# Reordered stages in a two-layer transformer kernel: statistics, units, an expert and a logarithm

## What was changed

Only the order of stages, the place of one copy and the waits that follow from it change; the arithmetic stays.

- VectorE's statistics of the input (`stats_x`) move from behind the second query unit's split to behind the first half of the scaling (`scale_qk(s, 0)`), before the first unit's split.
- TensorE and ScalarE turn the units kT0 to qT1 one step of layer B's attention sooner.
- Two of the four query copies of `copy_other_pads` (rows 64 to 127) go from ScalarE to VectorE, as the new `copy_other_q`.
- The second layer of the three-layer expert (`e2b`) moves ahead of the key projection `k11`; the third (`e2c`) ahead of `turn_pads`, and their GELUs move with them.
- VectorE's logarithm of the gates moves behind the gating of the output; TensorE's turning of `y` moves ahead of the cumulative sum.
- VectorE's `swiglu_lo` moves from the end of a period to the start of the next, and the SiLU of `k01` and the low part of `e2a` move a little later.

```diff
 SPARE = [("A", "q00"), ("B", "attn_out"), ("E", "e2a"), ("B", "hT"), ("A", "q01"), ("B", "qkv0"), ("B", "qkv1"),
-         ("E", "e3a"), ("A", "q10"), ("E", "e0"), ("A", "q11"), ("E", "e2b"), ("X", "v10"), ("X", "v11")]
+         ("E", "e3a"), ("E", "e2b"), ("A", "q10"), ("E", "e0"), ("A", "q11"), ("X", "v10"), ("X", "v11")]
...
 # ScalarE
                 qturned, qslot = turned_pads(seg, "qpT")
-                for r in range(4):
+                for r in range(2):
                     rows = slice(r * SLOT, (r + 1) * SLOT)
-                    last = act.activation(qTb[rows, 1:4, r, :], qturned[rows, 1:4], ACT.Copy)
-                    if r < 3:
-                        last.then_inc(q_spread.sem, 1)
-                last.then_inc(work_freed[qslot], 1)
+                    act.activation(qTb[rows, 1:4, r, :], qturned[rows, 1:4], ACT.Copy).then_inc(q_spread.sem, 1)
...
-                tanh_kg_of("k10"), project_q("q01"), copy_qkv(0), copy_qkv(1), gelu_of("e3a", h3a), tanh_kg_of("k11"),
-                project_q("q10"), gelu_of("e0", h0), project_q("q11"), gelu_of("e2b", h2b), gelu_of("e3b", h3b),
-                ("B", copy_first_k), ("B", copy_first_q), gelu_of("e2c", h2c), ("B", fetch_exp),
-                attend_b(0, 1), ("B", copy_other_pads), attend_b(2), turn("kT", k_turned, 0), attend_b(3), turn("qT", q_turned, 0), attend_b(4),
-                turn("kT", k_turned, 1), attend_b(5), ("B", lambda s: copy_outT_b(s, 0)), turn("qT", q_turned, 1),
+                tanh_kg_of("k10"), project_q("q01"), copy_qkv(0), copy_qkv(1), gelu_of("e3a", h3a), gelu_of("e2b", h2b),
+                tanh_kg_of("k11"), project_q("q10"), gelu_of("e0", h0), project_q("q11"), gelu_of("e3b", h3b),
+                gelu_of("e2c", h2c), ("B", copy_first_k), ("B", copy_first_q), ("B", fetch_exp),
+                attend_b(0, 1), ("B", copy_other_pads), turn("kT", k_turned, 0), attend_b(2), turn("qT", q_turned, 0),
+                attend_b(3), turn("kT", k_turned, 1), attend_b(4), turn("qT", q_turned, 1), attend_b(5),
+                ("B", lambda s: copy_outT_b(s, 0)),
...
 # VectorE
+            def copy_other_q(seg):
+                bank, slot = filled(seg, "qpT")
+                qturned = bank[:].bitcast(F16).rearrange("p (j t) -> p j t", j=4)
+                for r, done in ((2, q_spread_dve.sem), (3, work_freed[slot])):
+                    rows = slice(r * SLOT, (r + 1) * SLOT)
+                    dve.wait_ge(q_spread.sem, seg.of(q_spread, 4 if r == 2 else 6))
+                    dve.tensor_copy(qTb[rows, 1:4, r, :], qturned[rows, 1:4]).then_inc(done, 1)
...
-            run(dve, silu_kg("k00"), ("B", stats_of_o), ("B", layernorm_o), ("B", stats_of_b), silu_kg("k01"),
-                ("B", layernorm_b), gelu_lo("e2a", h2a), ("B", split_hT), silu_kg("k10"),
-                ("A", lambda s: sum_qk(s, 0, "k")), ("B", root_b), gelu_lo("e3a", h3a), silu_kg("k11"), ("B", pads),
-                gelu_lo("e0", h0), gelu_lo("e2b", h2b), ("A", lambda s: sum_qk(s, 0, "q")),
+            run(dve, silu_kg("k00"), ("E", swiglu_lo), ("B", stats_of_o), ("B", layernorm_o), ("B", stats_of_b),
+                ("B", layernorm_b), silu_kg("k01"), ("B", split_hT), silu_kg("k10"), gelu_lo("e2a", h2a),
+                ("A", lambda s: sum_qk(s, 0, "k")), ("B", root_b), gelu_lo("e3a", h3a), gelu_lo("e2b", h2b),
+                silu_kg("k11"), ("B", pads), gelu_lo("e0", h0), ("A", lambda s: sum_qk(s, 0, "q")),
                 ("A", lambda s: sum_qk(s, 1, "k")), ("A", lambda s: sum_qk(s, 1, "q")), ("A", root_qk),
-                ("A", lambda s: scale_qk(s, 0)), turn("kT", k_turned, 0), ("A", lambda s: scale_qk(s, 1)),
-                turn("qT", q_turned, 0), ("B", first_norm),
-                gelu_lo("e3b", h3b), turn("kT", k_turned, 1), turn("qT", q_turned, 1), ("X", stats_x),
-                gelu_lo("e2c", h2c), turn("kT", k_turned, 2), turn("qT", q_turned, 2),
+                ("A", lambda s: scale_qk(s, 0)), ("B", copy_other_q), ("X", stats_x), turn("kT", k_turned, 0),
+                ("A", lambda s: scale_qk(s, 1)), turn("qT", q_turned, 0), ("B", first_norm), gelu_lo("e3b", h3b),
+                turn("kT", k_turned, 1), gelu_lo("e2c", h2c), turn("qT", q_turned, 1),
+                turn("kT", k_turned, 2), turn("qT", q_turned, 2),
...
-                silu_v(1), ("X", gates_log), ("A", gate_o), silu_v(2), silu_v(3), ("B", swiglu_lo), ("X", take_cum),
+                silu_v(1), ("A", gate_o), silu_v(2), ("X", gates_log), silu_v(3), ("X", take_cum),
...
 # TensorE
                     if p == 3:
+                        pe.wait_ge(q_spread_dve.sem, seg.of(q_spread_dve, 1))
                         pe.wait_ge(*used(seg, "qpT"))
...
-                taps_of("k11", 1, 4), project_a("q10"), on_x("e0", up0), project_a("q11"),
-                deeper("e2b", l2, "e2a", h2a), deeper("e3b", e3u, "e3a", h3a), ("B", turn_pads),
-                deeper("e2c", l3, "e2b", h2b),
-                attend_b(0, 1, 2), k_unit(0), attend_b(3), q_unit(0), attend_b(4), k_unit(1), attend_b(5), q_unit(1),
+                deeper("e2b", l2, "e2a", h2a), taps_of("k11", 1, 4), project_a("q10"), on_x("e0", up0),
+                project_a("q11"), deeper("e3b", e3u, "e3a", h3a), deeper("e2c", l3, "e2b", h2b), ("B", turn_pads),
+                attend_b(0, 1), k_unit(0), attend_b(2), q_unit(0), attend_b(3), k_unit(1), attend_b(4), q_unit(1), attend_b(5),
...
-                project_v(3), ("X", cumulate), ("A", turn_y))
+                project_v(3), ("A", turn_y), ("X", cumulate))
```

More of the change, by code:

```diff
@@ L320, in build @@
         q_hi, q_lo = signal("q_hi", "B", 2), signal("q_lo", "B", 1)
-        q_spread = signal("q_spread", "B", 7)
+        q_spread = signal("q_spread", "B", 6)
+        q_spread_dve = signal("q_spread_dve", "B", 1)
         k_spread = signal("k_spread", "B", 1)
@@ L536, in build @@
         V_UNITS = ["v00", "v01", "v10", "v11"]
-        LO_PARTS = ("e2a", "e3a", "e0", "e2b", "e3b", "e2c")
+        LO_PARTS = ("e2a", "e3a", "e2b", "e0", "e3b", "e2c")
         @block.gpsimd
@@ L860, in route @@
                 act.activation(ex[:], ls[:], ACT.Exp).then_inc(route_exp.sem, 1)
-            gelus = ("e2a", "e3a", "e0", "e2b", "e3b", "e2c")
+            gelus = ("e2a", "e3a", "e2b", "e0", "e3b", "e2c")
             def gelu(seg, name, dst):
@@ L1333, in swiglu_lo @@
             def swiglu_lo(seg):
-                dve.wait_ge(*used(seg, "e1b"))
-                dve.wait_ge(h1_hi.sem, seg.of(h1_hi, 1))
+                dve.wait_ge(*used(segments[seg.n - 1], "e1b"))
+                dve.wait_ge(h1_hi.sem, seg.at("E", h1_hi, 1))
                 dve.tensor_tensor(h1[:, 1].rearrange("p c t -> p (c t)"), tanh_b[:],
@@ L1626, in values_b @@
                 if p == 0:
-                    wait_used(pe, seg, ["e0", "q11", "e2b"] if "E" in seg.offset and "A" in seg.offset
-                              else ["e0", "e2b"] if "E" in seg.offset else ["q10", "q11"])
+                    wait_used(pe, seg, ["e0", "q11"] if "E" in seg.offset and "A" in seg.offset
+                              else ["e2b", "e0"] if "E" in seg.offset else ["q10", "q11"])
                     pe.wait_ge(o_copied.sem, seg.at("B", o_copied, PAIRS))
```

## What the kernel has to compute

```python
# layer A, on layernorm(x)
q, k, v = x @ Wq, short_conv(x @ Wk), short_conv(x @ Wv)      # silu inside short_conv
q, k = group_rmsnorm(q, qnw, H), group_rmsnorm(k, knw, H)
cum = cumsum(log_sigmoid(x @ Wf + bf))                        # along the tokens
attn = softmax(causal(q @ k.T * scale + cum_t - cum_s))
out = rmsnorm(attn @ v) * onw * silu(x @ Wg)
x = x + layernorm(out @ Wo)
# layer B, on layernorm(x)
h = rms(x, n1_w); q, k, v = heads(h @ wq.T), heads(h @ wk.T), heads(h @ wv.T)
x = x + mute(softmax(causal(rms(q) @ rms(k).T)) @ v @ wo.T)
xf = rms(x, n2_w); wts = top2(softmax(xf @ gate_w.T))
o0 = gelu(xf @ e0_up.T) @ e0_down.T
o1 = silu(xf @ e1_w1.T) * (xf @ e1_w2.T) @ e1_down.T
o2 = gelu(gelu(gelu(xf @ e2_l1.T) @ e2_l2.T) @ e2_l3.T) @ e2_l4.T
o3 = gelu(gelu(xf @ e3_down.T) @ e3_up.T) @ e3_out.T
x = x + mute(wts[0]*o0 + wts[1]*o1 + wts[2]*o2 + wts[3]*o3)   # then layernorm, residual
```

## Where the time went without the edit

| what | value |
|---|---|
| time, median of 3 runs | 3315.12 us (3311.33 to 3322.44) |
| time of the profiled execution | 3317.48 us |
| its span | 3315.7 us |
| TensorE matmul (PE) busy | 2703.2 us, 82% |
| VectorE (DVE) busy | 2280.5 us, 69% |
| ScalarE (ACT) busy | 1633.7 us, 49% |
| GpSimd (POOL) busy | 1073.7 us, 32% |
| mean granted TensorE clock | 0.94 of full speed |

### Its profile

One profiled execution on the slowest core, in us unless ns is written; L12 is line 12 of the kernel. 1 busy time (PEld: TensorE's weight loads), 2 busy tenths in 40 slices (PEclk: granted clock), 3 DMA queues, 4 the chain that ended last, 5 costly groups with the idle time before them and its releaser, 6 DMA issues. The chain is left out here.

```text
span 3315.7 us, 58722 instructions
## 1 busy us (share of the span) xinstructions
PE 2703.2 (82%) x21376; PEld 1814.5 (55%) x21376; DVE 2280.5 (69%) x6114; ACT 1633.7 (49%) x2944; POOL 1073.7 (32%) x1536
## 2 busy tenths in 40 slices
PE   0788888888888888888888888888888888888875
PEld 0455565555565555556565556555556555555653
DVE  5467767667776677776777766767767766777663
ACT  0245445555544555544555544555544555554443
POOL 2232333333233333233333323333323333323320
PEclk9799999999999999999999999999999999999987
DMA  3110111111011111011111101111101111101110
GB/s 109 43 43 16 34 45 41 45 45 38 14 43 45 41 45 43 14 37 45 41 45 45 32 18 45 42 44 45 37 14 44 45 41 45 43 23 28 43 41 4
DMA packets 125109, 128.35 MB, mean 39 GB/s; under 512 B 30484, under 2 KB 111768, under 8 KB 124568
## 3 DMA queue, kind: packets, MB, share of 16 engines
q1 hardware_dynamic: 100248, 74.22, 8.5%
q0 software_dynamic: 24576, 50.38, 6.0%
HBM read 18.85 MB, written 4.98 MB: 7 GB/s over the span
## 5 line engine op out<-in xcount | busy, mean ns | idle before, releaser
L773 ACT ACTIVATE probs<-scores 128x768 f32<-128x768 f32 x256 | 207.4, 810 | 326.7 <-PE scores L1523 326.7
L1521 PE MATMUL scores<-arena 128*128 128x256 f16 (+1 forms) x1024 | 249.2, 254 | 79.0 <-DMA arena<-o_sb 79.0
L1447 PE MATMUL work<-w_k,xh 128*128 128x512 f16 x1024 | 304.7, 379 | 0.0
L1639 PE MATMUL pv<-probs,vb 128*32 128x256 f32 (+1 forms) x2048 | 257.4, 380 | 46.9 <-ACT probs L776 46.8
L604 POOL TENSOR_TENSOR o_sb<-arena 128x512 f32<-128x512 f32 x128 | 132.9, 1038 | 484.4 <-DVE arena L1079 484.4
L733 ACT ACTIVATE tanh_a<-work 128x512 f32<-128x512 f32 x256 | 152.8, 597 | 267.7 <-PE work L1447 264.5
L592 POOL TENSOR_TENSOR t_a<-mv_a,eps_ln 128x2 f32<-128x2 f32 x32 | 16.6, 517 | 727.2 <-DVE mv_a L980 727.2
L1522 PE MATMUL scores<-q,k 70*128 70x256 f16 (+3 forms) x1024 | 238.2, 255 | 0.0
L1498 PE MATMUL work<-ident,arena 128*128 128x128 f32 x1024 | 180.9, 305 | 52.2 <-DVE arena L1129 39.1
L1079 DVE SCALAR_TENSOR_TENSOR arena<-tanh_a,work 128x512 f32<-128x512 f32 x256 | 172.7, 684 | 66.8 <-ACT tanh_a L733 64.8
L776 ACT ACTIVATE probs<-scores 128x768 f32<-128x768 f32 x256 | 203.9, 809 | 13.5 <-PE scores L1620 12.6
(11 more groups left out here) (331 smaller groups left out, 7646.5 us busy)
## 6 DMA issues: line engine op xcount, KB each, us to landing
arena<-arena SPq DMA_DIRECT2D x512, 64.0 KB, 2.0
arena<-o_sb POOLq DMA_DIRECT2D x512, 64.0 KB, 2.3
k<-arena SPq DMA_DIRECT2D x256, 64.0 KB, 2.1
q<-o_sb POOLq DMA_DIRECT2D x256, 64.0 KB, 2.3
x_load<-in_L_attn_x SPq DMA_DIRECT2D x32, 128.0 KB, 2.1
x_keep<-in_L_attn_x SPq DMA_DIRECT2D x32, 128.0 KB, 2.1
out<-x_keep SPq DMA_DIRECT2D x32, 128.0 KB, 1.8
arena<-in_L_attn_kconv_w SPq DMA_DIRECT2D x1, 2048.0 KB
```

The source lines that it names most:

```text
L773: act.activation(probs[slot][:], src, ACT.Exp).then_inc(scores_read[slot], 1)
L1447: last = pe.matmul(out_ap, lhs(a, j), rhs(b, j), start=start and n == 0, stop=stop and n == total - 1)
L1521: pe.matmul(dst, k1[:, i, p, keys], q1[:, i, p, toks], start=True, stop=False)
L1639: last = pe.matmul(dst, vb[:, s, head, :], flat[:, s * 2 * T + i * width:s * 2 * T + (i + 1) * width], start=s == 0, stop=s == 1)
```

## Expected

TensorE was taken to bound most of a period, about 96.4 us a block; 2.3 us of transfer wait, about 1 of copies and units and about 0.8 at the GELU gave 4.1 us in 32 periods, 130 us: 3185 us, range 3105 to 3265.

## Timing with the edit

Run time went down by 5.7%.

The changed kernel takes 3125.0 us (median of 4 runs, 3120.72 to 3135.33) against 3316.4 us for the kernel before (median of 4, 3311.33 to 3322.44). The ratio is 0.943, with a 95% interval of 0.940 to 0.946: 191 us, or 5.8%, faster.

The account below looks back on a forecast made before the run.

Parts of the forecast that it names:

- A transfer held back by the order of another engine's list: Layer A's head pair 0: TensorE's wait for the first query stack ends with statistics ahead of the scaling, 2.3 us a period.
- Copies and units: Layer B's attention: units turned a pair sooner and two query copies moved from ScalarE to VectorE, about 1 us a period.
- The GELU before the second score pair: Before the second score pair: TensorE's 1.3 us wait for the last GELU shrinks as that expert runs ahead, about 0.8 us.
- The tail at zero: Period's end: the 1.4 us wait before turning y goes, but the cumulative sum waits for a later logarithm; counted as zero.
- The way to the other side: VectorE bounds that stretch, cumulative sum stalls PE 2 us more a period: 3345 us; slower by over 0.3% given 0.05.
- the sum of 4.1 us: Per-period gain: 2.3 us transfer wait, about 1 us copies and units, about 0.8 us GELU; 130 us over 32 periods.

## Review

### Why the prediction was right, and which terms were off

The forecast was 3185 us, 130 us faster than before, and the kernel took 3125 us. The largest single cause of the 191 us is the move of VectorE's input statistics, which let GpSimd issue the query stacks as soon as a unit was split. Moved alone in the kernel before, they took 91 us off (3316 to 3226 us); put back alone in the changed kernel, they cost 77 us (3125 to 3202 us). The second cause is the pair of query copies on VectorE with the units a step sooner: put back together in the changed kernel they cost 51 us. The gain lies in one stretch: from layer B's first score pair to layer A's first scores a period took 26.7 us before and takes 20.3 us after (means of 28 periods), while the rest of it went from 71.6 to 71.8 us.

- **A transfer held back by the order of another engine's list: right.** The forecast took 2.3 us a period for TensorE's wait for the first query stack and said that the statistics ahead of the scaling would end it. Before, the split of query unit 0 ended at 1605.1 us of the trace, GpSimd issued its first transfer at 1610.58, and TensorE waited until 1615.93. After, no DMA stands among TensorE's waits; with the statistics put back, they stand there again with 5.6 us in three periods. The mean period fell by 2.7 us with the statistics alone and rose by 2.3 us when they were put back. A part of the first gain came another way: with the statistics gone from among the unit splits, TensorE's waits for these splits fell by 0.7 us a period. How much GpSimd's list alone is worth, with the input's deviation moved behind the transfers there and VectorE's list as it was, was not tried. The Trainium skill says in "PSUM — Partial Sum Buffer", section "Engine vs sequencer instructions", that the queue of GpSimd is strictly first in, first out; the trace agrees, with transfers of finished data that stood for 5.5 us behind an input's statistics (1605.1 to 1610.58).
- **The clock behind that wait: not seen, and it gave little back there.** The term of the sum that was 2.3 us left out what the wait did to the clock. In 14 of 29 steady periods, those of 99.0 to 101.6 us, TensorE ran at half clock behind the wait, and the stretch from layer A's first scores to the start of the experts' last projections took 5.5 to 7.1 us in place of 4.2. That is 1.6 of the 3.7 us by which the long periods' mean (100.1 us) exceeds the short ones' (96.4 us). All long periods went with the statistics alone. But on average that stretch is hardly shorter now, 4.95 us after against 5.01 before: it runs at full clock, and TensorE waits 0.5 us there for layer B's attention output, for which it did not wait before. And with the statistics moved alone the clock fell at the turning of `y`, which took 3.45 us on average in place of 2.20.
- **Copies and units: right in kind, too small.** They were put at about 1 us a period and measured 1.7. ScalarE's two copies had taken 1.6 us, and on VectorE two take 1.15 us; besides, a key unit is now turned while TensorE would otherwise wait, before the third score pair, for the two copies that ScalarE still makes (1.6 us a period before, nothing after). Which of the two gave how much was not separated.
- **The GELU before the second score pair: wrong.** It was put at 0.8 us a period. With the expert alone put back the kernel took 3131 us, 6 us more at overlapping intervals. The exponentials of layer B start 17.29 us after the turning of `h` before and 17.40 us after it now: the wait of 1.3 us for the last GELU became one of 2.1 us for the first key copy, since ScalarE now does the expert's last GELU ahead of the copies and not behind them. The step that failed took a wait's length for its worth without following what the waiting engine needs next.
- **The tail at zero: right.** With the logarithm of the gates put back alone the kernel took 3121.6 us, against 3125.0. The wait before the turning of `y` did not go, as forecast, but fell from 1.4 us to 0.5, and the cumulative sum's rose from 0.9 to 1.9 us. From the second gate projection of the expert with the gate to the output projection it is 20.60 us before and 20.83 us after.
- **A term that was missing.** TensorE's wait for the normalized `h` fell from 0.94 to 0.23 us, as VectorE now does it before the SiLU of a key projection; by the traces that is 0.7 us a period, or 22 us in 31. It was not tried alone; with the expert put back, so that this move and the smaller ones of VectorE's list stay, the stretch from the output projection to layer B's first score pair takes 23.0 us against 23.7 before.
- **The way to the other side did not come.** The copies, the statistics and the splits on VectorE did not make it the bound of the middle: from layer B's first score pair to layer A's first scores the stretch shrank by 6.4 us. The cumulative sum does stall TensorE 1.0 us longer, not 2, and turning `y` waits 0.5 to 0.9 us less. The 3345 us given for this case, 30 us above the kernel before, do not follow from its 2 us either, which in 32 periods would be 64 us.

The parts put back one at a time cost 77, 51, 6 and 0 us, 134 of 191. What the runs leave open, the two traces account for in kind. Of the 6.1 us by which the mean period fell, 4.6 us are waits of TensorE (14.9 to 10.3 us a period) and 1.5 us are busy time for the same matmuls, mostly because 5.3 us of it in place of 8.0 are at half clock. The waits that fell are those for the first query stack (2.55 us to none), for ScalarE's copies at the third score pair (1.6 us to none), for the unit splits (1.3 to 0.6 us) and for `h` (0.9 to 0.2 us). So the sum of 4.1 us had the copies too small and lacked the splits, `h` and the clock; the 0.8 us at the GELU that did not come hid part of this, which is luck. These shares are read from the traces and were not each tried alone, and parts that shift the clock's falls do not add up one by one, as the logarithm shows: with it alone put back the turning of `y` ran at half clock in every second period, and the kernel took the same time.

### What to carry to other kernels

When an engine both computes and issues transfers, read what stands in its list ahead of the transfers: data that were ready waited 5.5 us here behind a result that nothing in that stage needed, and moving 0.8 us of statistics ahead took 91 us off the kernel. Look at several periods, not one: a fixed schedule can run in two kinds of periods, here of 96.4 and 100.1 us, with the clock at full speed behind a wait in one kind and at half in the other. Take the mean of each stretch before and after: it shows where a gain lies, here in one stretch of 26.7 us, and where the clock falls anew. And before counting a wait as gained, name what the waiting engine needs next; the wait for a GELU turned into a longer one for a copy.

### What the runs showed of the hardware that was not expected

- The clock falls behind a wait in some periods and not in others with the same program: after waits of 1.9 to 2.7 us the scores ran at full clock in 15 periods, after waits of 2.1 to 4.3 us at half clock in 14. It is not the length of the wait alone: with the statistics put back, one of 1.58 us was followed by half clock, and before one of 2.69 us by full clock. With the statistics moved alone, it fell at the turning of `y` in 28 of 29 periods behind waits of 0.90 and 1.37 us, where before it did in 6 of 29 behind 0.89 and 1.38 us. What decides it was not tested.
- A small VectorE instruction can stand still while GpSimd works. The product of 128x32 elements in the logarithm took 1.45 us before, next to GpSimd's 3.77 us normalization of the output, and 0.19 us after, when GpSimd had finished; before, it ended at 1556.38, 0.04 us after GpSimd did. With the logarithm alone put back it took 1.45 us again, and in all eight kernels its median is 1.45 us where it stood ahead of the gating and 0.19 us where it stood behind. In return the gating, which now runs beside that normalization, takes 3.94 us in place of 2.36, which gives back what the product gained. The first fence is one period of before, the second one of after, both timelines with the columns above:

```profile
1552.57 3.77 POOL L627 TENSOR_TENSOR arena<-o_sb,root_o 128x1024 f32<-128x1024 f32 x2 [3.14 <-DVE root_o L997]
...
1554.93 1.45 DVE L1036 TENSOR_TENSOR f<-f 128x32 f32<-128x32 f32 x1
```

```profile
1638.61 3.76 POOL L628 TENSOR_TENSOR arena<-o_sb,root_o 128x1024 f32<-128x1024 f32 x2 [3.14 <-DVE root_o L996]
...
1640.65 3.94 DVE L1173 TENSOR_TENSOR arena<-arena 128x1024 f32<-128x1024 f32 x2 [0.21 <-POOL arena L628]
...
1645.70 0.19 DVE L1035 TENSOR_TENSOR f<-f 128x32 f32<-128x32 f32 x1
```
